# The gated product of an FFN written back into its PSUM bank, and the residual add reading it there

## The diff under test

`gated` writes its product back into the PSUM bank of v in place of `s_r`, and reports on a semaphore of its own, `v_rv`. `add_x1` reads the product from that bank, and it is now this add that gives the bank back to TensorE. ScalarE may overwrite `s_r` as soon as `gated` has read it. `mean_scaled` becomes four operations of one column each, with one tensor operand and the reciprocal deviation as a per-partition scalar, in place of one operation with two tensor operands.

```diff
--- before.py
+++ after.py
@@ -224,7 +224,7 @@
     v_stat = [sem("v_stat1"), sem("v_stat2")]
     v_aggr = [sem("v_aggr1"), sem("v_aggr2")]
     v_nmr = [sem("v_nmr1"), sem("v_nmr2")]
-    v_x2 = sem("v_x2")
+    v_rv = sem("v_rv")
 
     g_b = sem("g_b")
     g_hb = sem("g_hb")
@@ -726,7 +726,7 @@
         def r_exp(c, q, h):
             w.wait_ge(*full("r", c, q, h))
             if c * 8 + 2 * q + h >= 2:
-                w.wait_ge(v_x2, c * 8 + 2 * q + h - 1)
+                w.wait_ge(v_rv, c * 8 + 2 * q + h - 1)
             act.activation(s_r[:, h, :], bank("r", c, q, h)[:], AF.Exp, scale=-1.0
                            ).then_inc(read_sem("r", c, q, h), 1)
 
@@ -905,21 +905,21 @@
         def gated(c, q, h):
             w.wait_ge(*full("v", c, q, h))
             w.wait_ge(a_r, ev(c, 8, 2 * q + h))
-            dve.tensor_tensor(out=s_r[:, h, :], in0=bank("v", c, q, h)[:], in1=s_r[:, h, :],
-                              op=OP.mult).then_inc(read_sem("v", c, q, h), 1)
+            dve.tensor_tensor(out=bank("v", c, q, h)[:], in0=bank("v", c, q, h)[:],
+                              in1=s_r[:, h, :], op=OP.mult).then_inc(v_rv, 1)
 
         def add_x1(c, q, h):
-            w.wait_ge(*readout("v", c, q, h))
+            w.wait_ge(v_rv, ev(c, 8, 2 * q + h))
             w.wait_ge(a_x1, (c + 1) * NT)
-            src = s_r[:, h, :].rearrange("p (a b) -> p a b", a=2)
+            src = bank("v", c, q, h)[:].rearrange("p (a b) -> p a b", a=2)
             dve.tensor_tensor(out=part(q, h), in0=src, in1=part(q, h), op=OP.add
-                              ).then_inc(v_x2, 1)
+                              ).then_inc(read_sem("v", c, q, h), 1)
 
         def stats(l, c, q, h):
             if l == 0:
                 w.wait_ge(*readout("out", c, q, h))
             else:
-                w.wait_ge(v_x2, ev(c, 8, 2 * q + h))
+                w.wait_ge(*readout("v", c, q, h))
             for tb in (2 * h, 2 * h + 1):
                 i = dve.bn_stats(out=s_stat[:, l, tb, q, :],
                                  in_=s_xm[:, tb, q * 256:(q + 1) * 256])
@@ -936,9 +936,11 @@
 
         def mean_scaled(l, c):
             w.wait_ge(a_rstd[l], c + 1)
-            dve.scalar_tensor_tensor(out=s_nmr[:, l, :], in0=s_mv[:, l, :, 0], scalar=-1.0,
-                                     in1=s_rstd[:, l, :], op0=OP.mult, op1=OP.mult
-                                     ).then_inc(v_nmr[l], 1)
+            for tb in range(NT):
+                i = dve.tensor_scalar(out=s_nmr[:, l, tb:tb + 1], in0=s_mv[:, l, tb, 0:1],
+                                      scalar1=s_rstd[:, l, tb:tb + 1], scalar2=-1.0,
+                                      op0=OP.mult, op1=OP.mult)
+            i.then_inc(v_nmr[l], 1)
 
         for c, m in SLOTS:
             g = c * KE + m
```

## What the kernel has to compute

```python
def reference(x, in_proj_w, conv_w, x_proj_w, dt_w, dt_b, A_param, D_param, out_w, out_b, W_r, W_k, W_v, mu_r, mu_k):
    # x: (8, 4096, 1024) f32; D_INNER 2048, D_STATE 16
    x = layernorm(x + mamba(x, ...))
    x = layernorm(x + ffn(x, ...))
    return x

def mamba(x):
    u, z = split(einsum('bld,ed->ble', x, in_proj_w), 2)
    u = silu(causal_depthwise_conv4(u, conv_w))
    x_dbl = einsum('bld,ed->ble', u, x_proj_w)
    dt_in, Bmat = x_dbl[..., :1], x_dbl[..., 1:]
    delta = softplus(dt_in * dt_w[:, 0] + dt_b)
    A = -exp(A_param)
    # scan over the sequence
    h = exp(A * d_t[..., None]) * h + d_t[..., None] * b_t[:, None, :]
    y = einsum('bdn,bn->bd', h, b_t)
    return einsum('bld,ed->ble', (y + u * D_param) * silu(z), out_w) + out_b

def ffn(x):
    x_prev = x shifted by one position
    xr = mu_r * x + (1 - mu_r) * x_prev
    xk = mu_k * x + (1 - mu_k) * x_prev
    r = sigmoid(einsum('btc,dc->btd', xr, W_r))
    k_act = square(relu(einsum('btc,dc->btd', xk, W_k)))
    return r * einsum('btc,dc->btd', k_act, W_v)
```

## The kernel as it stood

| | |
|---|---|
| time, median of 3 (lowest to highest) | 4134.7 us (4120.19 to 4142.03) |
| span of the profiled execution (core 3; all cores 4099.7 to 4133.9) | 4133.9 us |
| mean granted TensorE clock, die 0 / die 1 | 0.795 / 0.797 |
| POOL busy | 3615.6 us, 87% |
| DVE busy | 3428.5 us, 83% |
| PE busy | 2721.9 us, 66% |
| ACT busy | 2492.8 us, 60% |
| chain that ended last, by engine | issue 24%, POOL 24%, DVE 24%, PE 13%, DMA 8%, ACT 6% |

### Its profile

One profiled execution on the slowest core, in us unless ns is written; L12 is line 12 of the kernel. 1 busy time (PEld: TensorE's weight loads), 2 busy tenths in 40 slices (PEclk: granted clock), 3 DMA queues, 4 the chain that ended last, 5 costly groups with the idle time before them and its releaser, 6 DMA issues.

```text
span 4133.9 us, 52567 instructions; the slowest of 8 cores (4099.7 to 4133.9 us)
## 1 busy us (share of the span) xinstructions
PE 2721.9 (66%) x11520; PEld 1369.9 (33%) x11520; DVE 3428.5 (83%) x3224; ACT 2492.8 (60%) x4020; POOL 3615.6 (87%) x1615
## 2 busy tenths in 40 slices
PE   3546656676676776776567766767666775756677
PEld 0112213333343243333333233333333333422445
DVE  0488888889998898888998899988998899998931
ACT  1567765676656755676656665576556666566513
POOL 1499999899999999999899999999898999999910
PEclk7657757898778987788877987889877987767879
DMA  8565323121432224222341224222241213211123
GB/s 120 122 88 114 83 63 102 43 84 49 121 78 55 71 61 121 53 66 66 86 106 48 71 59 129 58 69 55 64 126 45 81 51 100 77 30 47 54 92 113
DMA packets 416231, 322.38 MB, mean 78 GB/s; under 512 B 310176, under 2 KB 335140, under 8 KB 407216
## 3 DMA queue, kind: packets, MB, share of 16 engines
q1 hardware_dynamic: 401536, 293.18, 25.7%
q0 software_dynamic: 14384, 25.83, 5.1%
HBM read 318.21 MB, written 42.75 MB: 87 GB/s over the span
## 4 chain that ended last, share of the span: by engine, by line
issue 24%; POOL 24%; DVE 24%; PE 13%; DMA 8%; ACT 6%; SPq 1%; DVEq 1%; POOLq 0%; ACTq 0%
POOL s_hb L1045 17%; DVE s_h L882 17%; PE p_d L445 8%; POOL s_bp L1036 6%; PE p_Y L445 4%; DVE s_bd L863 3%; DMA s_state<-s_h 3%; ACT p_a L619 3%; DMA s_win<-win_bf 2%; DVE s_xm L915 1%; DMA s_B<-xd_row 1%; DVEq L79 1%; PE p_d L516 1%; DVE s_stat L924 1%; ACT L619 1%
## 5 line engine op out<-in xcount | busy, mean ns | idle before, releaser
L1045 POOL TENSOR_TENSOR s_hb<-s_h,s_B 128x1024 fp32r<-128x1024 f32 x1024 | 2401.6, 2364 | 152.1 <-DVE s_h L882 82.7
L619 ACT ACTIVATE p_a<-s_dl,s_A 128x512 f32<-128x512 f32 x2048 | 1392.6, 686 | 901.1 <-DVE s_h L882 898.7
L445 PE MATMUL p_Y<-s_hb,s_identr 128*128 128x512 f32 x2048 | 923.2, 540 | 889.2 <-POOL s_hb L1045 886.5
L882 DVE TENSOR_TENSOR_SCAN s_h<-p_a,s_state,s_bp 128x512 f32<-128x512 f32 x1024 | 1235.4, 1263 | 98.4 <-POOL s_bp L1036 36.8
L1036 POOL TENSOR_TENSOR s_bp<-s_dl,s_B 128x1024 f32<-128x1024 f32 x512 | 1215.0, 2373 | 113.5 <-DMA s_B<-xd_row 108.0
L882 DVE TENSOR_TENSOR_SCAN s_h<-p_a,s_state,s_bd 128x512 f32<-128x512 f32 x1024 | 1238.3, 1263 | 9.3 <-DMA s_state<-s_h 6.9
L445 PEld LDWEIGHTS p_Y<-s_hb,s_identr 128*128 128x128 f32 x2048 | 397.6, 236 | 1298.7 <-issue 1281.6
L863 DVE TENSOR_TENSOR s_bd<-p_dl,s_B 128x1024 f32<-128x1024 f32 x512 | 599.6, 1212 | 150.0 <-ACT p_dl L640 139.3
L445 PE MATMUL p_d<-s_xbf,s_wz 128*128 128x512 bf16 x1024 | 375.3, 479 | 38.5 <-DVE s_xm L902 33.8
L619 ACT ACT_TABLE_LOAD x128 | 164.2, 1283 | 341.0 <-DVE s_h L882 341.0
L445 PE MATMUL p_d<-s_xbf,s_win 128*128 128x512 bf16 x1024 | 286.6, 426 | 64.7 <-DMA s_win<-win_bf 60.2
(11 more groups left out here) (63 smaller groups left out, 2024.3 us busy)
## 6 DMA issues: line engine op xcount, KB each, us to landing
s_win<-win_bf SPq DMA_DIRECT2D x128, 256.0 KB, 4.9
s_wz<-win_bf SPq DMA_DIRECT2D x128, 256.0 KB, 2.8
s_B<-xd_row SPq DMA_DIRECT2D x64, 512.0 KB, 5.7
s_wb<-wout_bf SPq DMA_DIRECT2D x32, 1024.0 KB, 5.2
s_wk<-wk_bf SPq DMA_DIRECT2D x64, 512.0 KB, 4.3
s_wb<-wr_bf SPq DMA_DIRECT2D x32, 1024.0 KB, 5.1
s_cd<-cd_bf SPq DMA_DIRECT2D x128, 128.0 KB, 3.1
s_state<-s_h SPq DMA_DIRECT2D x1024, 1.0 KB, 1.9
```

The lines of the kernel that those rows point to most:

```text
L445: return pe.matmul(out, lhsT, rhs, start=first, stop=last, skip_group_check=True)
L619: act.activation(p_a[(g * N + n) % 3][:], s_dl[g % 2][:], AF.Exp, scale=s_A[:, i:i + 1]).then_inc(a_exp, 1)
L882: dve.tensor_tensor_scan(out=h_of(g, p)[:, j, :], data0=p_a[(g * N + n) % 3][:], data1=b_of(g, p)[:, j, :], initial=s_state[:, i:i + 1], o ...
L1045: pool.tensor_tensor(out=s_hb[q % 2][:], in0=h_of(g, p)[:], in1=s_B[p][:], op=OP.mult).then_inc(g_hb, 1)
```

## Forecast, written ahead of the run

The prediction took POOL's products to set the pace in slots 12 to 15 and 0, so only POOL's idle time counts. Taking 65 us of its 82.7 us wait for scans off the time gave 4070 us, range 4035 to 4112.

## On the chip

Run time went down by 2.4%.

The changed kernel took 4036.86 us (median of 4 runs, 4034.32 to 4040.11), beside 4127.52 us for the kernel before on the same chip (median of 4, 4120.19 to 4142.03). The ratio is 0.9763, 95% interval 0.9732 to 0.9794: 90.7 us less by the medians. The profiled execution after spans 4034.9 us on core 1 (all cores 4008.2 to 4034.9).

A forecast was written before the change was run, and what follows sets the result against it.

The forecast's parts named there:

- GpSimd sets the pace, and the add stands behind it.: Slots 12 to 15 and 0: POOL's products fill nearly the whole slot; the L915 add, up to 11118 ns, waits behind them.
- The new durations.: L915 add 0.67 us without waiting; L908 product near 0.67 us; L939's 16.7 us become 64 operations, some 6 to 10 us.
- The chain pays only GpSimd's idle time behind scans, and of its 82.7 us it gives back 65.: POOL's waits for scans, 82.7 us, alone cost time; 65 us go, the rest stays or passes to p_Y waits.
- the discount: Taking off only 65 of POOL's 82.7 us of idle time, since some waits stay or are taken over by p_Y.
- Most of the 117 us is not on the path.: DVE gets back 117 us from the L915 adds, but most of it was said not to shorten the chain.
- The later release of the v bank.: The add frees the v bank two scans later than the product did; expected to end just ahead of the next claim.
- the other case, 4190 us: Bank claim comes earlier: TensorE waits some 5 us in 28 slots, POOL waits on p_Y, gain eaten; slower given 0.04.

## Afterwards

### Why the prediction had the direction and the cause right and the gain too small

The main cause of the outcome: the old residual add read two SBUF tensors and stood still behind the run of products of GpSimd (POOL), once in each of seven chunks for 11.1 us, with shorter standstills of other adds and of one short operation of the norm beside it. In a slot of 28 us DVE and GpSimd are both busy nearly throughout (29.45 and 30.00 of 30 us in a window of the changed kernel), so a pause of DVE is lost but for about 1 us. A one-element operation with two SBUF operands behind each add of the changed kernel cost 119 us against a one-element operation with one such operand; behind the first add of each chunk only, it cost 46 to 54 us, about half of the 91 to 98 that separate the two kernels by the medians and by the ratio. In the slot of that first add, pauses of 10.42, 9.93, 9.54 and 8.35 us, the last of them real work, made the slot longer by 9.22, 8.69, 8.43 and 7.08 us.

Point by point:

- **GpSimd sets the pace, and the add stands behind it.** Right, except that DVE is level with GpSimd and sets the pace as much. The one-element operation with two SBUF operands ended within 0.01 us of the end of GpSimd's run. The Trainium skill, page "SBUF — State Buffer", section "SBUF: two separate sides", has the rule: VectorE and GpSimd share a port pair, and of a VectorE operation with two SBUF inputs and a GpSimd operation that reads SBUF the one that starts first holds it for its whole instruction while the other is blocked. The trace agrees on who blocks whom: 9985 ns at most with two SBUF operands, 205 ns with one. It goes further in one respect: the add of 11.1 us stood through the ends of several GpSimd instructions, not of one.
- **The new durations.** Right. The add was put at 0.67 us and took 669 ns; the product, now written to PSUM, 683 ns against 675; the 64 small norm operations 9.1 us in all against the 6 to 10 forecast (204 ns each against 100, but overlapping). But no gain was booked for the norm operation, and with the old one put back into the changed kernel it took 4044.58 us, 9.6 us more than the changed kernel with a harmless one-element operation behind each add on the same chip.
- **The chain pays only GpSimd's idle time behind scans, and of its 82.7 us it gives back 65.** This is the step that failed. The 65 us were the whole of the forecast gain (4070 us), and 90.7 came. On core 3, from which the 82.7 us were read, the waits for scans fell from 88.2 us (both kinds of product) to 6.7, so 81.5 went, and the waits for `p_Y`, to which part was to pass, did not grow (69.1 to 65.2). But core 3 had the most of these waits. Over the eight cores 65.1 us went in the mean (74.9 to 9.8), as much as the term, while the spans fell by 92.2 us in the mean (4112.9 to 4020.7). So the discount was wrong for the core it was made for, and in the mean what failed is the word "only". GpSimd's own busy time fell by 17.3 us (3616.9 to 3599.6), its waits for `s_B` by 8.1 and for `p_Y` by 5.0; waits for casts and the stretch behind its last instruction grew by 3.6 together. The fall of the busy time is clear of noise: 3615.6 to 3618.8 on all cores before, 3599.3 to 3600.1 after. The waits for `s_B` (111.5 us before, 103.4 after) are between 107.3 and 114.8 in the experiments' means, so their part isn't put down to the change. Where the busy time went, the timeline of the kernel before shows, DVE and then GpSimd in slot 14:

```profile
1033.49 0.81 DVE L915 TENSOR_TENSOR s_xm<-s_r,s_xm 128x512 f32<-128x512 f32 x1
...
1029.07 4.69 POOL L1045 TENSOR_TENSOR s_hb<-s_h,s_B 128x1024 fp32r<-128x1024 f32 x2
1033.72 2.81 POOL L1036 TENSOR_TENSOR s_bp<-s_dl,s_B 128x1024 f32<-128x1024 f32 x1
1036.48 2.35 POOL L1045 TENSOR_TENSOR s_hb<-s_h,s_B 128x1024 fp32r<-128x1024 f32 x1
```

  The blocking works the other way too: the product that came while the add was under way took 2.81 us, 0.46 more than the next. On core 3, 39 products took over 2.5 us before, 15.6 us above the median in all, and none after.
- **What the slowest core adds.** Core 3 set the time in the profile before. Besides the seven adds of 11.1 us it had three of 7.7 us, where the other cores had none to three; one of them made the stretch from gate 13 to gate 14 last 34.7 us in place of 27.8. The prediction took its numbers from this core alone and named no such adds.
- **"Most of the 117 us is not on the path."** Wrong as a statement, and at odds with the forecast's own sum, which had 65 of the 117 on it. Of the 122.8 us by which DVE's busy time fell, the median time gave back 90.7. Even the same load without any standstill, 110.9 us of statistics read from PSUM, cost 72 us: from gate 13 to gate 15 a slot became 30.9 us long in place of 28, with DVE busy for 30.00 of 30 us. Only the first of these slots hid the addition (27.9 us against 27.5). Some of the 72 us may come from the banks, which that kernel held longer: TensorE waited 20.2 us for its adds.
- **The later release of the v bank.** Right that no cost shows. The prediction's price of the other case, 4190 us, doesn't follow from its own terms, as 28 slots of 5 us are 140 us, on top of 4070 or 4134.7. TensorE's waits (core 1 after, core 3 before) name the first residual add (36.1 us after, 34.4 before) and the gate (122.6 us after, 243.6 before), and none is on the add that now frees the bank. The release alone, with the product left in SBUF, wasn't tried.

How the loss splits, on core 1 over seven chunks, one profile each: with one standstill put back in a chunk, the time between gates grew by 49 us; from gate 13 to gate 1 the old kernel took a further 24 us more than with that one standstill, presumably from its shorter ones; the first norm's slot has 8, and the longer first standstill 4. That is 85 of 91 us. The small terms are rough: the slot from gate 1 to gate 2 alone differs by 10 us between the changed kernel and the one with a harmless small operation (208.9 and 198.7), whose times agree.

### What to carry to other kernels

Look at the longest of a group and not only at its mean: here an add of 2506 ns in the mean beside a twin of 673 was a blocked one, and its minimum of 660 told what it costs when it isn't. Beside a GpSimd that runs tensor products without a break, keep one tensor operand of each VectorE operation in PSUM (shown here for 128x512 f32), or make it a per-partition scalar (shown for one column), even in operations of a few elements. Where two engines are level in a stretch, the gain to book is each long pause less the little that the slot can absorb, about 1.2 us here. The idle row of the engine behind it is a part of the gain and not the whole: read it on several cores, since it lay between 64 and 88 us here, and add what the blocking takes from that engine's own busy time.

### What was unexpected of the hardware

The standstill has no single length. In slot 13 the add that started at 995.41 stood through several ends of back-to-back products and got through only when GpSimd had run out of work at 1005.98:

```profile
989.75 9.32 POOL L1045 TENSOR_TENSOR s_hb<-s_h,s_B 128x1024 fp32r<-128x1024 f32 x4
999.03 2.35 POOL L1036 TENSOR_TENSOR s_bp<-s_dl,s_B 128x1024 f32<-128x1024 f32 x1
1001.36 2.33 POOL L1045 TENSOR_TENSOR s_hb<-s_h,s_B 128x1024 fp32r<-128x1024 f32 x1
1003.65 2.33 POOL L1036 TENSOR_TENSOR s_bp<-s_dl,s_B 128x1024 f32<-128x1024 f32 x1
```

In slot 14 the same operation took 0.81 and 1.61 us: it got through at the next end of a product, and the product behind it waited. The one-element operation shows both kinds, 1457 ns in the median and 9985 at most. One might think that the long kind goes with a stock of work waiting for GpSimd, but the kernel before also has adds of 7.7 us, eleven on its eight cores, in the very place of the short ones. One of them, DVE and then GpSimd:

```profile
2011.02 7.74 DVE L915 TENSOR_TENSOR s_xm<-s_r,s_xm 128x512 f32<-128x512 f32 x1
...
2008.91 2.38 POOL L1045 TENSOR_TENSOR s_hb<-s_h,s_B 128x1024 fp32r<-128x1024 f32 x1
2011.23 2.38 POOL L1036 TENSOR_TENSOR s_bp<-s_dl,s_B 128x1024 f32<-128x1024 f32 x1
2013.54 2.37 POOL L1045 TENSOR_TENSOR s_hb<-s_h,s_B 128x1024 fp32r<-128x1024 f32 x1
2015.84 2.37 POOL L1036 TENSOR_TENSOR s_bp<-s_dl,s_B 128x1024 f32<-128x1024 f32 x1
```

This add began 0.27 us ahead of the end of a product (2008.91 + 2.38 = 2011.29), just as the one of 0.81 us in slot 14 did (1033.49, with the product's end at 1033.76). One went through at that end, the other let three more products pass. What decides between them is open.
